# Slot attention's first iteration: keys' product ahead of the first query, values in two halves

## The chip, the cores and the metric

The kernel runs on all 8 NeuronCores of one Trainium2 chip. Each core works alone on 4 of the 32 sequences and holds all weights. The metric is the device time in microseconds of the slowest core. Before: a median of 202.82 us over 3 runs (202.52 to 203.0).

## The reference, cut to what matters

A stack of four pairs of layers on `x` of 32 sequences x 128 tokens x 128 features, each adding to `x` after a layer norm, with a context of 77 rows per sequence. The change touches one layer, the slot attention of the third pair:

```python
Pn = rmsnorm(P, input_norm_w)            # P: the context, 77 rows
k_proj = Pn @ Wk.T
v_proj = Pn @ Wv.T
for _ in range(3):
    sn = rmsnorm(slots, slot_norm_w)     # slots: the normalised x
    q_proj = sn @ Wq.T
    scores = einsum('bkd,bmd->bkm', q_proj, k_proj) * SCALE
    attn = softmax(scores, axis=-2)      # over the slots (tokens)
    attn = attn / (attn.sum(-1) + EPS)
    updates = einsum('bkm,bmd->bkd', attn, v_proj)
    slots = gru_cell(updates, slots, ...)
```

Keys and values are made once and used in all three iterations. Everything is float32.

## The kernel before

The program is written by hand, one instruction list per engine, tied by semaphores; each engine works its list strictly in order. The 4 sequences of a core are handled as two pairs (`u` or `g` 0 and 1). A pair has 2 x 128 = 256 columns. PSUM has 8 banks of 512 columns; in the slot phase pair `u` owns banks 4u to 4u+3, and `cols(0)` and `cols(1)` are the two halves of a bank.

The work around the change, in `SlotAttention` and `SlotsContext`:

- The phase before (mixture of experts) ends with the turns (transposes, `chip.turn`, L277) of pair 0's normalised input; ACT copies them out as the slots' state `slots_h` (L1939).
- PE then works the first iteration in the order of L1900 to L1930. `queries` (L1826) multiplies the state with the query weights, `mean_squares` (L1819) sums the squares for the rms norm, `hidden_new`, `hidden_r` and `hidden_z` (L1836, L1832, L1842) are the GRU's products with the state. `scores` (L1856) needs the keys `slots_kT` and the query copied by ACT (L1956). `spread_rms` (L1848) brings the rms factors, which POOL makes (L2161), into the scores' layout. `updates` (L1865) needs the values `slots_v` and the shares. `turn_updates`, `gate_r`, `gate_z`, `new_state` (L1873 to L1887) end the iteration.
- In the first iteration alone, PE also makes the keys (`make_k`, L1692, one product of 308 columns), the values (`make_v`, L1697, one product per sequence) and the turns of pair 1. All three stand between `hidden_new` of pair 0 and `scores` of pair 0.
- DVE multiplies scores and factors (`factors`, L2045), takes the minimum (L2051), and after ACT's exponentials (L1972) makes the shares (L2062). Pair 0 and pair 1 follow each other in this.
- ACT copies the keys (L1709, 308 columns), all values in one instruction (L1715, 512 columns) and pair 1's state (L1939), in this order, ahead of pair 0's scores.

The values' products lie in bank 5, where pair 1's query is also written; so PE waits for the values' copy ahead of the second query (L1912).

Of the kernel before, what the change touches and what calls it, by code (L numbers as in the profile page):

```python
# [63 lines left out]
def seq(j):  # L64

    return slice(j * TOK, (j + 1) * TOK)
# [25 lines left out]
def by_seq(ap):  # L92
    return ap.rearrange("p (b d) -> p b d", d=DIM)
# [1553 lines left out]
class SlotsContext:  # L1647


    SCALE = DIM ** -0.5  # L1650
    BANK, V_BANK = 4, 5

    def __init__(self, chip):
        self.chip, self.w = chip, chip.w["slots"]
# [37 lines left out]
        self.chip.nc.tensor.matmul(self.chip.bank[:, self.BANK, 0:KCOLS], self.w["w_k"],  # L1692
                                   self.unitT[:, :], start=True, stop=True).then_inc(self.made, 1)

    def make_v(self, pe):
        for j in range(SEQS):
            last = self.chip.nc.tensor.matmul(self.chip.bank[0:KEYS, self.V_BANK, seq(j)],  # L1697
                                              self.unitT[:, j * KEYS:(j + 1) * KEYS],
                                              self.w["w_v"], start=True, stop=True)
        last.then_inc(self.made, 1)  # L1700
# [8 lines left out]
        self.chip.nc.scalar.copy(self.kT[:, :], self.chip.bank[:, self.BANK, 0:KCOLS])\  # L1709
            .then_inc(self.taken, 1)  # L1710

    def take_v(self, act):
        act.wait_ge(self.made, 3)
        act.wait_ge(self.consts, 5)
        self.chip.nc.scalar.copy(self.v[0:KEYS, :, 0:DIM], by_seq(self.chip.bank[0:KEYS, self.V_BANK, :]))\  # L1715
            .then_inc(self.v_ready, 1)

    def fold(self, pool):
# [45 lines left out]
class SlotAttention(Phase):  # L1764
# [44 lines left out]
    def tensor(self, pe):  # L1809
# [13 lines left out]
        def queries(it, u):  # L1823

            pe.wait_ge(self.h_ready, nth(it, u))
            nc.tensor.matmul(bank(u, 1), w["w_q"], self.h[u][:, :], start=True, stop=True)\  # L1826
                .then_inc(self.q_made, 1)
# [69 lines left out]
        pe.wait_ge(ctx.folded, 3)  # L1897
        pe.wait_ge(ctx.consts, 5)
        for it in range(SLOT_ITERS):
            queries(it, 0)  # L1900
            mean_squares(it, 0)
            hidden_new(it, 0)
            if it == 0:
                ctx.make_k(pe)
                ctx.make_v(pe)
                chip.turn(pe, self.p, 1, TURN[1])
                pe.wait_ge(ctx.taken, 2)
            scores(it, 0)
            hidden_r(it, 0)
            spread_rms(it, 0)  # L1910
            if it == 0:
                pe.wait_ge(ctx.v_ready, 1)  # L1912
            queries(it, 1)
            mean_squares(it, 1)
            scores(it, 1)
            hidden_new(it, 1)
            spread_rms(it, 1)
            updates(it, 0)
            hidden_r(it, 1)
            hidden_z(it, 1)  # L1920
            hidden_z(it, 0)
            turn_updates(it, 0)
            updates(it, 1)
            gate_r(it, 0)
            gate_z(it, 0)
            new_state(it, 0)
            turn_updates(it, 1)
            gate_r(it, 1)
            gate_z(it, 1)
            new_state(it, 1)  # L1930
# [11 lines left out]
    def scalar(self, act):  # L1942
# [57 lines left out]
        for it in range(SLOT_ITERS):  # L2000
            square_h(it, 0)
            if it > 0:
                tanh_z(it - 1, 1)
            take_q(it, 0)
            if it == 0:
                take_hidden(it, 0)
                ctx.take_k(act)
                ctx.take_v(act)
            else:
                new_tanh(it - 1, 1)  # L2010
            if it == 0:
                self.take_turned(act, 1)
            take_scores(it, 0)
            square_h(it, 1)
            if it > 0:
                take_hidden(it, 0)
            take_q(it, 1)
            exps(it, 0)
            take_scores(it, 1)
            take_hidden(it, 1)  # L2020
            exps(it, 1)
            take_updates(it, 0)
            tanh_r(it, 0)
            tanh_z(it, 0)
            take_updates(it, 1)
            new_tanh(it, 0)
            tanh_r(it, 1)
# [901 lines left out]
```

## Time and profile before

| | |
|---|---|
| median of 3 runs | 202.82 us (202.52 to 203.0) |
| the profiled execution | 202.51 us |
| its span, first to last instruction | 200.7 us on core 0 (cores 200.4 to 200.7) |
| PE busy, share of the span | 183.5 us, 91% |
| DVE busy | 138.0 us, 69% |
| ACT busy | 107.3 us, 53% |
| POOL busy | 53.3 us, 27% |
| slot phase, from first query to the last turn | 124.0 to 165.3 us of the span |

The times in the trace count from the span's start. A float32 product shows as two instructions (x2), each with its own weight load (PEld). The end of a matmul is modelled and includes its way through the array, so that a row's length is longer than the time until the next may start; the chain of waits takes this out and gives each matmul the time from the end before it to its own.

### The profile page before, as it was taken

How to read it: one execution, taken by the hardware profiler on the slowest of the kernel's cores; microseconds unless marked ns; L12 is line 12 of the kernel's file. 1: busy time of each engine (PE TensorE's matmuls, PEld its weight loads, DVE VectorE, ACT ScalarE, POOL GpSimd, SP SyncE). 2: the span in 40 equal slices, each digit the busy share in tenths (PEclk: the TensorE clock that was granted, in tenths of full speed). 3: DMA queues.
4: the chain of work that ended last, by engine and by line, in shares of the span. 5: the costliest groups of instructions: out<-in, count | busy, mean ns of one | idle time of the engine just before them, and what ended most of it. 6: DMA issues, size and time to landing. Idle time of an engine off the chain costs nothing.

```text
span 200.7 us, 3504 instructions; the slowest of 8 cores (200.4 to 200.7 us)
## 1 busy us (share of the span) xinstructions
PE 183.5 (91%) x1132; PEld 146.6 (73%) x1132; DVE 138.0 (69%) x473; ACT 107.3 (53%) x288; POOL 53.3 (27%) x105
## 2 busy tenths in 40 slices
PE   8889998999999978999998998999989878998993
PEld 5568897878887857878875878877767665367772
DVE  2596677497678789987497985367666594966723
ACT  2566656835345854655586652747667441542241
POOL 8354361010003022654010011203103018361110
PEclk9999999999999999999999999999999999999998
DMA  5951997000000000000000000000000000000001
GB/s 94 288 179 23 319 306 235 12 0 0 0 3 0 2 2 3 0 0 2 3 0 0 2 3 0 0 0 3 0 0 2 2 3 0 0 0 0 5 0 52
DMA packets 4546, 7.74 MB, mean 39 GB/s; under 512 B 1763, under 2 KB 3555, under 8 KB 4144
## 3 DMA queue, kind: packets, MB, share of 16 engines
q1 hardware_dynamic: 4528, 7.52, 12.6%
q8 instruction: 9, 0.15, 0.3%
q14 instruction: 9, 0.07, 0.1%
HBM read 6.90 MB, written 0.26 MB: 36 GB/s over the span
## 4 chain that ended last, share of the span: by engine, by line
PE 64%; DVE 19%; ACT 5%; POOL 5%; issue 5%; POOLq 0%; DVEq 0%; ACTq 0%
PE bank L1116 7%; PE bank L1135 6%; PE bank L684 6%; PE bank L851 6%; PE bank L1493 4%; PE bank L821 3%; PE bank L1462 2%; PE bank L277 2%; PE bank L1126 2%; DVE xn L268 2%; PE bank L1856 2%; DVE head_below L706 2%; PE bank L1826 2%; DVE head_largest L711 2%; PE bank L1848 1%
## 5 line engine op out<-in xcount | busy, mean ns | idle before, releaser
L255 POOL TENSOR_TENSOR ln_shifted_var<-ln_mean_var,ln_eps 128x2 f32<-128x2 f32 x16 | 3.2, 202 | 72.1 <-DVE ln_mean_var L249 71.0
L1187 ACT ACTIVATE wide<-bank,w_tree_in 128x256 f32<-128x256 f32 (+1 forms) x32 | 13.5, 470 | 13.3 <-DVE tree_decide L1221 13.3
L951 ACT COPY head_powersT<-bank 128x384 f32<-128x384 f32 (+1 forms) x32 | 13.5, 433 | 12.5 <-PE bank L821 10.1
L684 PE MATMUL bank<-x_own_kT,head_qT 128*128 128x308 f32 x64 | 19.4, 427 | 0.9 <-DVE head_below L729 0.6
L851 PE MATMUL bank<-x_placed_v,head_powersT 128*128 128x36 f32 (+1 forms) x140 | 18.2, 269 | 0.0
L230 PE MATMUL bank<-idle 128*128 128x256 bf16 x120 | 17.3, 294 | 1.0 <-POOL rms_eps L377 1.0
L851 PEld LDWEIGHTS bank<-x_placed_v,head_powersT 128*128 128x128 f32 (+1 forms) x140 | 17.7, 191 | 0.4
L1116 PE MATMUL bank<-xnT,w_tree_in 128*128 128x256 f32 (+1 forms) x64 | 17.1, 384 | 0.0
L1135 PE MATMUL bank<-wide,w_tree_out 128*128 128x256 f32 (+1 forms) x64 | 16.5, 379 | 0.0
L230 PEld LDWEIGHTS bank<-idle 128*128 128x128 bf16 x120 | 12.6, 106 | 3.4 <-POOL rms_eps L377 1.0
L1232 DVE SCALAR_TENSOR_TENSOR wide<-bank,w_tree_in,wide 128x256 f32<-128x256 f32 (+1 forms) x32 | 14.1, 479 | 1.3 <-PE bank L1126 0.6
L821 PE MATMUL bank<-w_first,head_powers 128*128 128x128 f32 (+1 forms) x70 | 12.3, 280 | 2.0 <-issue 1.1
L684 PEld LDWEIGHTS bank<-x_own_kT,head_qT 128*128 128x128 f32 x64 | 11.1, 190 | 4.0 <-issue 1.2
L1116 PEld LDWEIGHTS bank<-xnT,w_tree_in 128*128 128x128 f32 (+1 forms) x64 | 11.4, 189 | 2.3 <-ACT wide L1187 1.0
L268 DVE TENSOR_SCALAR xn<-x_stream,ln_mean_var,ln_rstd 128x128 f32<-128x128 f32 x32 | 9.5, 341 | 4.6 <-POOL ln_rstd L260 4.6
L1135 PEld LDWEIGHTS bank<-wide,w_tree_out 128*128 128x128 f32 (+1 forms) x64 | 10.9, 190 | 1.0
L1221 DVE TENSOR_SCALAR tree_decide<-bank,w_tree_in 128x256 bf16<-128x256 f32 x16 | 7.7, 479 | 5.8 <-PE bank L1116 5.8
L821 PEld LDWEIGHTS bank<-w_first,head_powers 128*128 128x128 f32 (+1 forms) x70 | 8.4, 147 | 4.4 <-ACT head_powers L940 1.5
L260 POOL TENSOR_TENSOR ln_rstd<-ln_shifted_var,minus_half 128x2 f32<-128x2 f32 x16 | 11.2, 698 | 1.3
L940 ACT ACTIVATE head_powers<-head_below 128x616 f32<-128x616 f32 x14 | 10.1, 721 | 1.7 <-DVE head_below L722 1.0
L1462 PE MATMUL bank<-xnT,w_moe 128*128 128x256 f32 x36 | 9.9, 394 | 0.0
L725 DVE TENSOR_REDUCE head_largest<-bank 128x8 f32<-128x616 f32 x8 | 6.4, 798 | 5.1 <-PE bank L684 5.1
(280 smaller groups left out, 424.4 us busy)
## 6 DMA issues: line engine op xcount, KB each, us to landing
w_moe<-in_moe SPq DMA_DIRECT2D x1, 1184.0 KB, 10.5
w_tree_in<-in_tree_in SPq DMA_DIRECT2D x1, 1029.0 KB, 9.1
w_tree_out<-in_tree_out SPq DMA_DIRECT2D x1, 1024.0 KB, 5.4
w_gated<-in_gated SPq DMA_DIRECT2D x1, 776.0 KB, 12.2
w_slots<-in_slots SPq DMA_DIRECT2D x1, 580.0 KB, 6.9
w_masks<-in_masks SPq DMA_DIRECT2D x1, 335.8 KB, 9.5
w_x<-in_x SPq DMA_DIRECT2D x1, 323.5 KB, 5.6
x_stream<-in_x SPq DMA_DIRECT2D x2, 128.0 KB, 3.6
```

The source lines that it names most:

```text
L230: self.nc.tensor.matmul(self.bank[:, bank, cols(0)], self.idle[:, :], self.idle[:, 0:1].broadcast_to([128, PAIR * TOK]), start=True, stop= ...
L260: self.nc.gpsimd.tensor_tensor(out=self.rstd[:, seqs(g)], in0=self.shifted[:, seqs(g)], in1=self.minus_half[:, seqs(g)], op=ALU.pow).then_ ...
L268: last = self.nc.vector.tensor_scalar(self.xn[:, j, :], self.x[:, j, :], self.mean_var[:, j, 0:1], self.rstd[:, j:j + 1], ALU.subtract, AL ...
L684: last = chip.nc.tensor.matmul(chip.bank[:, self.SCORES + quad, 0:QUAD * KEYS], buf.qT[:, quad, seq(j)], self.context.own_kT[:, j, :, :] . ...
L821: last = nc.tensor.transpose(bank[0:m, self.TURNED + g, at * TOK:(at + 1) * TOK], powers[:, 128 * c:128 * c + m], chip.ident[:, :])
L851: last = nc.tensor.matmul(bank[:, self.SUMS, to:to + self.WIDTH].rearrange("p (h d) -> p h d", d=HEAD_DIM + 1), buf.powersT[0:m, part, at ...
L951: nc.scalar.copy(buf.powersT[:, q % QUADS, 0:size], bank[:, self.TURNED + g, 0:size])\
L1116: nc.tensor.matmul(bank[0:m, self.IN + k % self.IN_BANKS, cols(0)], w_in[:, at:at + m], chip.xnT[:, cols(g)], start=True, stop=True)\
L1135: nc.tensor.matmul(bank[:, self.OUT[g], cols(0)], w_out[0:m, t, c, :], self.masked[0:m, k % self.BUFFERS, cols(g)], start=(k % self.PER == ...
L1187: nc.scalar.activation(self.act_of[0:m, k % self.BUFFERS, cols(g)], bank[0:m, self.IN + k % self.IN_BANKS, cols(0)], ACT.Silu, bias=b_in[0 ...
L1232: nc.vector.scalar_tensor_tensor(out=self.masked[0:m, k % self.BUFFERS, cols(g)], in0=bank[0:m, self.COUNT + c, cols(0)], scalar=target[0: ...
L1462: nc.tensor.matmul(bank[:, self.up_bank(m), cols(0)], w["w_up"][:, self.order[n], :], chip.xnT[:, cols(g)], start=True, stop=True).then_in ...
```

## The change

Four things, all in the first slot iteration:

1. PE: `make_k` moves from behind `hidden_new` of pair 0 to the head of the iteration, ahead of the first query. ACT's copy of the keys moves with it.
2. PE: `make_v` and ACT's `take_v` are split by pair. The products of pair 0 go to the second half of bank 4, behind the scores of pair 0; those of pair 1 to the second half of bank 6, between `mean_squares` and `scores` of pair 1.
3. The turns of pair 1 move with the first half; behind them come the spread of pair 0, the second query and then `hidden_r` of pair 0 (before: `hidden_r`, spread, query).
4. The waits follow: the wait for the first values stands ahead of the second `mean_squares` (bank 4), that for the second ahead of pair 1's updates.

```diff
--- before.py
+++ after.py
@@ -1648,7 +1648,7 @@
 
 
     SCALE = DIM ** -0.5
-    BANK, V_BANK = 4, 5
+    BANK, V_BANKS = 4, (4, 6)
 
     def __init__(self, chip):
         self.chip, self.w = chip, chip.w["slots"]
@@ -1692,9 +1692,15 @@
         self.chip.nc.tensor.matmul(self.chip.bank[:, self.BANK, 0:KCOLS], self.w["w_k"],
                                    self.unitT[:, :], start=True, stop=True).then_inc(self.made, 1)
 
-    def make_v(self, pe):
-        for j in range(SEQS):
-            last = self.chip.nc.tensor.matmul(self.chip.bank[0:KEYS, self.V_BANK, seq(j)],
+    def v_out(self, u):
+        return self.chip.bank[0:KEYS, self.V_BANKS[u], cols(1)]
+
+
+    def make_v(self, pe, u):
+        if u == 0:
+            pe.wait_ge(self.taken, 2)
+        for a, j in enumerate(range(SEQS)[seqs(u)]):
+            last = self.chip.nc.tensor.matmul(self.v_out(u)[:, seq(a)],
                                               self.unitT[:, j * KEYS:(j + 1) * KEYS],
                                               self.w["w_v"], start=True, stop=True)
         last.then_inc(self.made, 1)
@@ -1709,10 +1715,10 @@
         self.chip.nc.scalar.copy(self.kT[:, :], self.chip.bank[:, self.BANK, 0:KCOLS])\
             .then_inc(self.taken, 1)
 
-    def take_v(self, act):
-        act.wait_ge(self.made, 3)
+    def take_v(self, act, u):
+        act.wait_ge(self.made, 3 + u)
         act.wait_ge(self.consts, 5)
-        self.chip.nc.scalar.copy(self.v[0:KEYS, :, 0:DIM], by_seq(self.chip.bank[0:KEYS, self.V_BANK, :]))\
+        self.chip.nc.scalar.copy(self.v[0:KEYS, seqs(u), 0:DIM], by_seq(self.v_out(u)))\
             .then_inc(self.v_ready, 1)
 
     def fold(self, pool):
@@ -1897,21 +1903,28 @@
         pe.wait_ge(ctx.folded, 3)
         pe.wait_ge(ctx.consts, 5)
         for it in range(SLOT_ITERS):
+            if it == 0:
+                ctx.make_k(pe)
             queries(it, 0)
             mean_squares(it, 0)
             hidden_new(it, 0)
             if it == 0:
-                ctx.make_k(pe)
-                ctx.make_v(pe)
-                chip.turn(pe, self.p, 1, TURN[1])
                 pe.wait_ge(ctx.taken, 2)
             scores(it, 0)
-            hidden_r(it, 0)
-            spread_rms(it, 0)
             if it == 0:
+                ctx.make_v(pe, 0)
+                chip.turn(pe, self.p, 1, TURN[1])
+                spread_rms(it, 0)
+                queries(it, 1)
+                hidden_r(it, 0)
                 pe.wait_ge(ctx.v_ready, 1)
-            queries(it, 1)
+            else:
+                hidden_r(it, 0)
+                spread_rms(it, 0)
+                queries(it, 1)
             mean_squares(it, 1)
+            if it == 0:
+                ctx.make_v(pe, 1)
             scores(it, 1)
             hidden_new(it, 1)
             spread_rms(it, 1)
@@ -1920,6 +1933,8 @@
             hidden_z(it, 1)
             hidden_z(it, 0)
             turn_updates(it, 0)
+            if it == 0:
+                pe.wait_ge(ctx.v_ready, 2)
             updates(it, 1)
             gate_r(it, 0)
             gate_z(it, 0)
@@ -2001,22 +2016,25 @@
             square_h(it, 0)
             if it > 0:
                 tanh_z(it - 1, 1)
+            else:
+                ctx.take_k(act)
             take_q(it, 0)
             if it == 0:
                 take_hidden(it, 0)
-                ctx.take_k(act)
-                ctx.take_v(act)
+                take_scores(it, 0)
+                ctx.take_v(act, 0)
+                self.take_turned(act, 1)
+                square_h(it, 1)
             else:
                 new_tanh(it - 1, 1)
-            if it == 0:
-                self.take_turned(act, 1)
-            take_scores(it, 0)
-            square_h(it, 1)
-            if it > 0:
+                take_scores(it, 0)
+                square_h(it, 1)
                 take_hidden(it, 0)
             take_q(it, 1)
             exps(it, 0)
             take_scores(it, 1)
+            if it == 0:
+                ctx.take_v(act, 1)
             take_hidden(it, 1)
             exps(it, 1)
             take_updates(it, 0)
```

PE, first iteration. L1826 is the query, L1819 the means, L1836 `hidden_new`, L1692 the keys' product, L1697 the values', L277 the turns, L1856 the scores, L1832 `hidden_r`, L1848 the spread. Before, from behind pair 0's first query on:

```order
L1819 MATMUL bank<-slots_mean_col,wide 128x1 x2
L1836 MATMUL bank<-slots_h,w_slots 128x256
L1692 MATMUL bank<-slots_ctx_unitT,w_slots 128x308
L1697 MATMUL bank<-w_slots,slots_ctx_unitT 77x128 x4
L277 MATMUL bank<-w_first,xn 128x128 x2
L1856 MATMUL bank<-wide,slots_kT 77x128 x2
L1832 MATMUL bank<-slots_h,w_slots 128x256
L1848 MATMUL bank<-w_first,slots_rms 77x128 x2
L1826 MATMUL bank<-slots_h,w_slots 128x256
```

The same of the changed kernel, from pair 0's query on (L1832 is now the query, L1825 the means, L1842 `hidden_new`, L1862 the scores, L1703 the values' product, L1854 the spread, L1838 `hidden_r`):

```order
L1832 MATMUL bank<-slots_h,w_slots 128x256
L1825 MATMUL bank<-slots_mean_col,wide 128x1 x2
L1842 MATMUL bank<-slots_h,w_slots 128x256
L1862 MATMUL bank<-wide,slots_kT 77x128 x2
L1703 MATMUL bank<-w_slots,slots_ctx_unitT 77x128 x2
L277 MATMUL bank<-w_first,xn 128x128 x2
L1854 MATMUL bank<-w_first,slots_rms 77x128 x2
L1832 MATMUL bank<-slots_h,w_slots 128x256
L1838 MATMUL bank<-slots_h,w_slots 128x256
L1825 MATMUL bank<-slots_mean_col,wide 128x1 x2
L1703 MATMUL bank<-w_slots,slots_ctx_unitT 77x128 x2
L1862 MATMUL bank<-wide,slots_kT 77x128 x2
```

Ahead of pair 0's scores the keys' and values' products and the turns are gone; two values' products and the turns stand behind them, the other two ahead of pair 1's scores.

ACT, the same place. Before, L1939 is the copy of the state, L1950 the square, L1956 the copy of the query, L1965 the half-hidden, L1709 and L1715 the copies of keys and values, L1961 of the scores:

```order
L1939 COPY slots_h<-bank 128x256
L1950 ACTIVATE wide<-slots_h 128x256
L1956 ACTIVATE wide<-bank 128x256
L1965 ACTIVATE slots_half_hidden<-bank,slots_half_b 128x256
L1709 COPY slots_kT<-bank 128x308
L1715 COPY slots_v<-bank 77x4x128
L1939 COPY slots_h<-bank 128x256
L1961 COPY slots_scores<-bank 77x256
```

After (L1954 state, L1965 square, L1715 keys, L1971 query, L1980 half-hidden, L1976 scores, L1721 values):

```order
L1954 COPY slots_h<-bank 128x256
L1965 ACTIVATE wide<-slots_h 128x256
L1715 COPY slots_kT<-bank 128x308
L1971 ACTIVATE wide<-bank 128x256
L1980 ACTIVATE slots_half_hidden<-bank,slots_half_b 128x256
L1976 COPY slots_scores<-bank 77x256
L1721 COPY slots_v<-bank 77x2x128
L1954 COPY slots_h<-bank 128x256
```

The keys' copy stands ahead of the query's; pair 0's scores ahead of the values' copy, which is half as long; the second values' copy comes later, behind pair 1's scores.

## Rows read from the trace of the kernel before

**Rows 1.** The page's head: span of the slowest core.

```profile
span 200.7 us, 3504 instructions; the slowest of 8 cores (200.4 to 200.7 us)
```

**Rows 2.** Busy time by stretch, core 0: PE, PEld, DVE, ACT, POOL; then PE clock.

```profile
122.90:129.40 6.50, 5.82 (x42) 5.00 (x40) 2.67 (x13) 3.88 (x10) 1.56 (x3) 1.00 0.00 0
129.40:136.30 6.90, 6.08 (x34) 4.69 (x34) 4.12 (x15) 4.04 (x15) 1.09 (x2) 1.00 0.00 0
```

**Rows 3.** The chain that ended last: start, us, what (PE from end to end).

```profile
125.58 0.52 PE bank L1692 x2
...
126.10 0.87 PE bank L1697 x8
...
126.98 0.22 PE bank L277 x2
...
127.19 0.44 PE bank L1856 x4
...
127.63 0.43 PE bank L1832 x2
...
128.50 0.45 PE bank L1826 x2
...
131.13 0.43 DVE slots_scores L2045
...
132.04 0.89 ACT slots_powers L1972 x4
...
133.62 0.71 PE bank L1865 x4
```

**Rows 4.** Timeline, start of the slot phase: start, us, engine, line, operation, [idle].

```profile
123.09 0.38 PE L277 MATMUL bank<-w_first,xn 128*128 128x128 f32 x2
...
123.50 0.37 ACT L1939 COPY slots_h<-bank 128x256 f32<-128x256 f32 x1 [4.41 <-PE bank L277]
...
124.02 0.67 PE L1826 MATMUL bank<-slots_h,w_slots 128*128 128x256 f32 x2 [0.55 <-ACT slots_h L1939]
...
124.73 0.38 ACT L1956 ACTIVATE wide<-bank 128x256 f32<-128x256 f32 x1 [0.34 <-PE bank L1826]
...
124.91 0.68 PE L1836 MATMUL bank<-slots_h,w_slots 128*128 128x256 f32 x2
...
125.62 0.47 ACT L1965 ACTIVATE slots_half_hidden<-bank,slots_half_b 128x256 f32<-128x256 f32 x1 [0.51 <-PE bank L1836]
```

**Rows 5.** Timeline: pair 1's normalised input, state copy, and the copy behind it.

```profile
125.60 0.60 DVE L268 TENSOR_SCALAR xn<-x_stream,ln_mean_var,ln_rstd 128x128 f32<-128x128 f32 x2 [0.36 <-POOL ln_rstd L260]
...
127.50 0.37 ACT L1939 COPY slots_h<-bank 128x256 f32<-128x256 f32 x1
...
127.76 0.38 ACT L1961 COPY slots_scores<-bank 77x256 f32<-77x256 f32 x1
```

**Rows 6.** Timeline: means of pair 1, and a product behind a wait.

```profile
128.77 0.50 PE L1819 MATMUL bank<-slots_mean_col,wide 128*128 128x1 f32 x4
...
136.31 0.70 PE L1879 MATMUL bank<-slots_update,w_slots 128*128 128x256 f32 x2 [0.46 <-ACT slots_update L1979]
```

**Rows 7.** Timeline: POOL's power and the spread of pair 1.

```profile
129.62 0.69 POOL L2161 TENSOR_TENSOR slots_rms<-slots_energy,minus_half 128x2 f32<-128x2 f32 x1 [3.38 <-DVE slots_energy L2038]
...
130.37 0.66 PE L1848 MATMUL bank<-w_first,slots_rms 128*77 128x128 f32 x4
```

**Rows 8.** Timeline: DVE's shares of pair 0.

```profile
130.62 0.42 DVE L2062 TENSOR_TENSOR slots_powers<-slots_powers,slots_total 77x256 f32<-77x256 f32 x1
```

**Rows 9.** Timeline: spread and factors of pair 0.

```profile
127.90 0.60 PE L1848 MATMUL bank<-w_first,slots_rms 128*77 128x128 f32 x4
...
128.61 0.42 DVE L2045 TENSOR_TENSOR slots_scores<-slots_scores,bank 77x256 f32<-77x256 f32 x1 [2.40 <-PE bank L1848]
```

**Rows 10.** Timeline, third iteration: factors of pair 1.

```profile
155.84 0.42 DVE L2045 TENSOR_TENSOR slots_scores<-slots_scores,bank 77x256 f32<-77x256 f32 x1 [0.45 <-PE bank L1848]
```

**Rows 11.** Busy time by stretch, the kernel's end, core 0.

```profile
196.00:200.00 4.00, 1.32 (x12) 1.13 (x11) 1.69 (x4) 0.38 (x1) 0.00 (x0) 0.92 0.23 66
```

## The prediction

> **What bounds the kernel now.** I read the page first: one core runs 200.7 us from first to last instruction [rows 1], and the profiled execution took 202.51 us, so 1.81 us lie around the span and are taken as fixed. Then the busy time by stage. In the first slot iteration TensorE (PE) is busy 5.82 of 6.50 us and then 6.08 of 6.90, at a granted clock of 1.00 [rows 2]. ScalarE (ACT) has 3.88 and 4.04, VectorE (DVE) 2.67 and 4.12. PE is the fullest engine but not full. Which of its waits matter is only seen in the chain of waits [rows 3]. The reader should see there that the chain first runs through PE alone: keys' product 0.52, values' product 0.87, the turn of pair 1 0.22, scores 0.44, half of the reset gate 0.43, the spread of pair 0 (four pieces like the scores, 0.44), the second query 0.45. Then comes pair 1's softmax: factors on DVE at 131.13, exponentials on ACT at 132.04, updates on PE at 133.62, and from there everything behind. So what the change is worth is how much earlier pair 1's factors start. Pair 0's own softmax starts earlier too, but its update is not what the end hangs on: PE, in its own order, waits for pair 1's shares at 133.62.
>
> **The change part by part.** PE's times in rows 3 run from end to end. I go on the same way.
>
> *Keys' product first.* The turns of pair 0 start at 123.09 and take 0.22 of PE's time, so PE is free from about 123.31; the first query starts only at 124.02, behind ACT's copy of pair 0's state (123.50 to 123.87) [rows 4]. The product needs 0.52 [rows 3] and fits in (123.31 + 0.52 = 123.83). Its inputs are old: before, the query's wait on the folded weights and the constants was already ended by that copy alone. So 0.52 us leave the path. If the cover were gone (product starting 0.2 later) the query would be 0.01 late. ACT's copy of the keys now stands behind the square of pair 0, before the copy of the query, which started at 124.73 after 0.34 us of idleness [rows 4]. Copies of this size follow each other at 0.26 us (127.50 and 127.76 [rows 5]); with 308 columns that is about 0.32, so it ends inside that gap. The query's copy stays at 124.73 to 125.11.
>
> *Scores of pair 0 ahead of the values, values in halves.* PE's half of the GRU, `hidden_new`, ends at 125.59 (124.91 + 0.68) [rows 4]. Now the ends are: scores 125.59 + 0.44 = 126.03; values of pair 0, half of 0.87, 126.47; turn of pair 1, 0.22, 126.69. The turn needs pair 1's normalised input, ready at 126.20 (125.60 + 0.60) [rows 5]; its start is about 126.30, so it is covered by 0.1. Before, the turn ended at 127.19. The spread for pair 0 ends at 127.13 instead of 128.50 (127.90 + 0.60 [rows 9]).
>
> *ACT between them.* Half-hidden at 125.62 as before [rows 4]; scores' copy at 126.07; values' copy, waiting for 126.47, at 126.50; pair 1's state copy 0.26 behind it, 126.77 to 127.14. Before it stood at 127.50 [rows 5]. That is 0.73 earlier.
>
> *The wait that comes instead.* PE is through with the spread's work at about 126.96 and the second query now stands next in its order: it waits for that copy, until 127.14 + 0.06 = 127.20 (the lag of PE behind POOL's 130.31 in [rows 7]). A 256-column product behind a wait takes 0.70 [rows 6]. So the query ends at 127.90. Queued behind it on PE are the reset gate's half of pair 0, means, values of pair 1, scores, `hidden_new` and the spread of pair 1; DVE's factors and POOL's power of pair 1 wait for those.
>
> *PE from there.* 127.90 + 0.43 (reset half) = 128.33; means of squares, which no row prices as PE's time alone: its row lasts 0.50, it ended 0.32 after the query's end (128.95 to 129.27) [rows 3, 6], and I take 0.40 between these: 128.73; values of pair 1, 0.44: 129.17; scores 0.44: 129.61; `hidden_new` 0.43: 130.04; spread 0.44: 130.48. The spread needs POOL's power: in before that started 0.85 after the means' start (128.77, 129.62) and took 0.69 [rows 7]. With the means starting at about 128.17 it is ready near 129.71; the spread starts at 130.48 - 0.60 = 129.88. Covered by 0.11, the lag of 0.06 taken off. The scores need the second query's copy, ready about 128.3, and start at 129.0: the 0.22 us that PE waited there before is now filled with values' work.
>
> *Sum.* Before, the spread of pair 1 ended at 131.03 (130.37 + 0.66) [rows 7], DVE was busy with pair 0's shares until 131.04 [rows 8], and factors started at 131.13. After, DVE is free near 129.7: spread of pair 0 ends 127.13, factors start 0.11 later (128.50 to 128.61 [rows 9]), the exponentials 0.91 behind them (131.13 to 132.04), and the updates may start 1.58 behind those (132.04 to 133.62) [rows 3]: 129.73. So factors of pair 1 start at 130.48 + 0.11 = 130.59, **0.54 us earlier**. ACT's second values' copy falls between 129.9 and 130.3, while the exponentials of pair 1 start at about 131.5. It costs nothing, and would need to be over 1 us late to count. PE's updates of pair 0 start behind the spread, at about 130.3 instead of 131.09, and leave PE free before pair 1's shares at 133.08 (before: 133.62). From there the order is the old one in all three iterations, so I carry 0.54 to the end. The other two iterations have no changed instruction, and no data transfer waits in this stage.
>
> *Bounds.* The means' price moves the sum by 0.08 up or 0.10 down. If ACT's copies follow each other at their length of 0.37 and not at 0.26, state copy and factors come 0.11 later. On the good side POOL is the limit: its power would let the spread start at 129.77 and, behind a wait, end 0.66 later, so the factors start at 130.54, a gain of 0.59; with the means' 0.08 alone it would be 0.62. On the bad side both add up: 0.54 - 0.10 - 0.11 = 0.33. The mechanism gives 0.33 to 0.62.
>
> *More instructions.* The change adds one copy on ACT and moves instructions on both engines' streams by a place. One row shows that a place can cost: the third iteration's factors of pair 1 start at 155.84 after 0.45 us of idleness [rows 10], although the spread before them had the same length as in the others; in the first iteration the same step stood 0.09 behind the shares. I call it a stall tied to the place in the stream; DVE's stream is unchanged and should keep it. The Trainium skill ("Runtime: NRT & Kernel Launch", Instruction fetch mechanics) says that engines take their instructions in blocks of 256 and that crossing a boundary is mostly hidden; by that rule a shifted stream would cost nothing here, and the row shows a stall that is not hidden, though it does not show that a block boundary is the cause.
>
> **Forecast.** The profiled execution would take 202.51 - 0.54 = 201.97; that execution lies 0.31 below the median of the runs, 202.82, so I forecast 202.82 - 0.54 = 202.28.
>
> **The rivals.**
> - *A stall of the size of rows 10 lands on ACT's or PE's part of the chain.* For it: both streams are shifted, and 0.45 - 0.05 = 0.40 is a seen price. Against: none of the rows of ACT and PE in this stage shows one. It gives -0.54 + 0.40 = -0.14: 202.68.
> - *The second query waits longer than I say.* It now stands ahead of work that needs nothing from pair 1 (reset half of pair 0). Each 0.1 us by which the state copy is late goes straight to the factors. At a start of 127.74 the whole gain is gone. For it: the copy stands behind three ACT instructions that each wait for PE. Against: both what it waits for (the turn's end, 126.69) and what stands ahead of it (126.77) come at nearly the same time, and both are moved by PE alone. With most of the gain gone, 0.1 left: 202.72.
> - *Slower: PE's clock falls.* A new hole of about 0.2 us opens ahead of the second query. The stage is at 1.00 with 0.68 us of idleness in 6.50 [rows 2]; the only late stretch below, 0.92 in 196 to 200, has PE busy 1.32 of 4 us [rows 11]. If the clock fell from 2.4 to 1.2 GHz in this stage, each microsecond of PE's work on the chain would take two; past 0.54 us of such work the kernel is slower, and the 3.0 us of PE's work from the second query to the spread (0.43 + 0.43 + 0.40 + 0.44 + 0.44 + 0.43 + 0.44) would make it 202.82 - 0.54 + 3.0 = 205.3. Against: the new order leaves less idleness in total, not more.
>
> **How the numbers follow.** Forecast 0.72, stall 0.10, late query 0.12, clock 0.06. A measurement of this kernel tells about 0.2%, 0.41 us, from no change. Inside the forecast's 0.33 to 0.62 I put five parts of six over 0.41: 0.60 faster. The rest of it, 0.12, with the stall and the late query gives 0.34 for no change. Slower is the clock, 0.06. The range takes the forecast's bounds with the spread of medians (about 0.2) and reaches over the first two rivals: 201.9 to 202.75.
>
> **What would show it.** In the profile after: the keys' product between the turns and the first query, the query still about 0.15 behind ACT's copy; the state copy of pair 1 0.7 earlier; a wait on PE of about 0.2 ahead of the second query, ended by ACT; no wait ahead of pair 1's scores; no POOL wait ahead of pair 1's spread; factors of pair 1 0.54 earlier, and the same distance to every later stage. The forecast is wrong if a wait over 0.3 stands ahead of the second query, if the factors come closer to 131.13 than 0.4, or if a later stage gives the lead back.

## The result, and the profile after

| | before | after |
|---|---|---|
| median of 19 runs each | 202.65 us | 202.15 us (201.88 to 202.57) |
| ratio of after to before, with 95% interval | | 0.9975 (0.9969 to 0.9982) |
| the profiled execution | 202.51 us | 202.18 us |
| its span on the slowest core | 200.7 us (core 0) | 200.4 us (core 6) |
| spans of the cores | 200.4 to 200.7 us | 200.0 to 200.4 us |

The change makes the kernel 0.50 us faster: 0.25%, and the interval lies outside of "no change". The forecast was 0.54 us. As a time it was 202.28 us, taken from a median before of 202.82 over 3 executions; over 19 that median is 202.65, so the two times (202.28 and 202.15) are further apart than the two gains.

The page's line of busy times, after:

```profile
PE 183.9 (92%) x1132; PEld 146.7 (73%) x1132; DVE 138.0 (69%) x473; ACT 107.4 (54%) x289; POOL 53.6 (27%) x105
```

The same two stretches as in [rows 2] (columns: PE, PEld, DVE, ACT, POOL, PE clock, DMA share, GB/s):

```profile
122.90:129.40 6.50, 6.45 (x46) 5.35 (x45) 2.90 (x13) 4.46 (x14) 1.71 (x4) 1.00 0.00 0
...
129.40:136.30 6.90, 5.75 (x36) 4.67 (x35) 4.14 (x13) 3.71 (x12) 0.96 (x2) 1.00 0.00 0
```

PE is busy 6.45 of 6.50 us in the first stretch (5.82 before) and 5.75 of 6.90 in the second (6.08 before): work has moved forward. The clock stays at 1.00, as in [rows 2].

The slowest core of after is core 6, where the slot phase starts 0.33 us later in the span than on core 0 of before (turns of pair 0 at 123.42 and 123.09). So from here on every time is counted from the start of the turns of pair 0, which stand ahead of all that was changed, and written with a plus sign. The timeline of after, for the steps of the prediction (L1832 query, L1842 `hidden_new`, L1862 scores, L1854 spread, L1954 and L1721 ACT's copies of the state and of the values, L2063 factors, L2080 shares, L1871 updates):

```profile
123.42 0.38 PE L277 MATMUL bank<-w_first,xn 128*128 128x128 f32 x2
...
123.64 0.68 PE L1692 MATMUL bank<-slots_ctx_unitT,w_slots 128*128 128x308 f32 x2
...
123.84 0.37 ACT L1954 COPY slots_h<-bank 128x256 f32<-128x256 f32 x1 [4.41 <-PE bank L277]
...
124.26 0.70 PE L1832 MATMUL bank<-slots_h,w_slots 128*128 128x256 f32 x2
...
125.24 0.68 PE L1842 MATMUL bank<-slots_h,w_slots 128*128 128x256 f32 x2
...
126.63 0.41 PE L277 MATMUL bank<-w_first,xn 128*128 128x128 f32 x2
...
126.83 0.37 ACT L1721 COPY slots_v<-bank 77x256 f32<-77x256 f32 x1
...
127.09 0.37 ACT L1954 COPY slots_h<-bank 128x256 f32<-128x256 f32 x1
...
127.52 0.70 PE L1832 MATMUL bank<-slots_h,w_slots 128*128 128x256 f32 x2
...
129.26 0.70 POOL L2179 TENSOR_TENSOR slots_rms<-slots_energy,minus_half 128x2 f32<-128x2 f32 x1 [2.68 <-DVE slots_energy L2056]
...
130.20 0.60 PE L1854 MATMUL bank<-w_first,slots_rms 128*77 128x128 f32 x4
...
130.90 0.42 DVE L2063 TENSOR_TENSOR slots_scores<-slots_scores,bank 77x256 f32<-77x256 f32 x1 [0.85 <-PE bank L1854]
...
132.92 0.42 DVE L2080 TENSOR_TENSOR slots_powers<-slots_powers,slots_total 77x256 f32<-77x256 f32 x1
...
133.48 0.68 PE L1871 MATMUL bank<-slots_v,slots_powers 78*128 78x129 f32 x4 [0.68 <-DVE slots_powers L2080]
```

The reader should see: the keys' product starts at 123.64, when the turns have taken their 0.22, and nothing behind it is late for that. `hidden_new` starts at +1.82 in both kernels (125.24 here, 124.91 in [rows 4]). The state copy of pair 1 is at +3.67 instead of +4.41 [rows 5]. The second query stands behind it (127.46 to 127.52) and takes 0.70. Pair 1's spread starts at 130.20, its power having been ready at 129.96. The factors are at +7.48 instead of +8.04: 0.56 earlier. The updates are at +10.06 instead of +10.53: 0.47 earlier.

The chain of waits of after, PE from end to end, where [rows 3] had keys, values, turn, scores, reset half, spread and query:

```profile
127.52 0.70 PE bank L1832 x2
...
128.22 0.43 PE bank L1838 x2
...
128.65 0.34 PE bank L1825 x4
...
128.99 0.50 PE bank L1703 x4
...
129.49 0.44 PE bank L1862 x4
...
129.93 0.43 PE bank L1842 x2
...
130.36 0.45 PE bank L1854 x4
```

The chain now enters PE at the second query and runs through reset half, means, second values, scores, `hidden_new` and spread. That is the row of work that the prediction named.

| start, from pair 0's turns | before | after | difference |
|---|---|---|---|
| factors of pair 0 | +5.52 | +4.16 | -1.36 |
| factors of pair 1, first iteration | +8.04 | +7.48 | -0.56 |
| updates of pair 1, first iteration | +10.53 | +10.06 | -0.47 |
| updates of pair 1, second iteration | +22.71 | +22.21 | -0.50 |
| updates of pair 1, third iteration | +35.25 | +34.74 | -0.51 |
| first turn of the next phase | +44.10 | +43.59 | -0.51 |

The 1.36 us of pair 0 are nowhere in the end; pair 1's half microsecond is all of it, and it is kept through two further iterations. This is so on all eight cores, not only on the slowest: pair 1's factors stand at +8.04 or +8.05 before and at +7.48 after, its updates of the third iteration at +35.22 to +35.25 and at +34.73 or +34.74.

### The profile page after: what moved, and what is told of

Read it like the earlier page. It is cut to its first block, busy times and chain, and to the rows that moved or that the text cites. A ratio compares the mean times of both kernels' runs of the same rounds, so it can differ in the third digit from the quotient of the medians.

```text
span 200.4 us, 3507 instructions; the slowest of 8 cores (200.0 to 200.4 us)
## 1 busy us (share of the span) xinstructions
PE 183.9 (92%) x1132; PEld 146.7 (73%) x1132; DVE 138.0 (69%) x473; ACT 107.4 (54%) x289; POOL 53.6 (27%) x105
## 4 chain that ended last, share of the span: by engine, by line
PE 63%; DVE 18%; ACT 5%; issue 4%; POOL 3%; DMA 3%; SPq 1%; POOLq 0%; DVEq 0%; ACTq 0%
PE bank L1116 7%; PE bank L1135 6%; PE bank L684 6%; PE bank L851 6%; PE bank L1493 4%; PE bank L821 3%; DMA w_rest<-in_rest 3%; PE bank L1462 2%; PE bank L1126 2%; PE bank L277 2%; PE bank L1832 2%; DVE head_below L706 2%; DVE head_largest L711 2%; PE bank L1862 2%; DVE xn L268 2%
## 5 line engine op out<-in xcount | busy, mean ns | idle before, releaser
L230 PE MATMUL bank<-idle 128*128 128x256 bf16 x120 | 17.8, 300 | 1.0 <-POOL rms_eps L377 1.0
```

Of the source, the lines that this page charges most:

```text
L230: self.nc.tensor.matmul(self.bank[:, bank, cols(0)], self.idle[:, :], self.idle[:, 0:1].broadcast_to([128, PAIR * TOK]), start=True, stop= ...
```

## The experiments

All were timed in five rounds beside the kernel before. In the experiments on PE's order Theory A is the prediction's: what counts is the work that stands on PE ahead of pair 1's spread. In late_wait_moved and extra_wait it is one on the lag behind a wait. The table gives the median of the kernel and its ratio to the kernel before; positions are from pair 0's turns.

| kernel | median, us | ratio (95%) | factors 1 | updates 1 | updates 1, 2nd iteration |
|---|---|---|---|---|---|
| full_again | 202.22 | 0.9983 (0.9974 to 0.9992) | +7.48 | +10.06 | +22.20 |
| keys_only | 202.22 | 0.9980 (0.9971 to 0.9989) | +7.55 | +10.03 | +22.21 |
| values_only | 203.39 | 1.0044 (1.0030 to 1.0058) | +8.74 | +11.31 | +23.45 |
| late_wait_moved | 202.06 | 0.9978 (0.9969 to 0.9987) | +7.48 | +9.97 | +22.14 |
| extra_wait | 202.16 | 0.9975 (0.9965 to 0.9984) | +7.48 | +10.06 | +22.21 |
| reset_in_hole | 202.00 | 0.9963 (0.9952 to 0.9975) | +7.17 | +9.75 | +21.89 |
| both_mends | 201.71 | 0.9959 (0.9946 to 0.9972) | +7.18 | +9.67 | +21.85 |
| values_in_hole | 201.69 | 0.9949 (0.9936 to 0.9963) | +7.05 | +9.53 | +21.71 |
| values_in_hole_2 | 201.63 | 0.9940 (0.9927 to 0.9954) | +7.05 | +9.53 | +21.71 |
| keys_reset_late | 201.82 | 0.9952 (0.9938 to 0.9966) | +7.30 | +9.79 | +21.97 |
| reset_late_always | 201.81 | 0.9949 (0.9935 to 0.9962) | +7.05 | +9.53 | +21.66 |

The medians of the kernel before in the three groups were 202.67, 202.72 and 202.74. The times separate steps of 0.3 us. The positions separate smaller ones: the eight cores of one execution agree within 0.02 in the first iteration and within 0.03 in the second.

### full_again

The changed kernel, unedited. 

> The changed kernel once more, as the yardstick for the others in the same company. Both theories: about 0.50 us under the kernel before, the distance already measured; from the start of pair 0's turns, pair 1's factors at +7.48 us, its updates at +10.06, those of the second iteration at +22.21 (before: +8.04, +10.53, +22.71).

Measured: +7.48, +10.06, +22.20, 0.45 us under the kernel before. The yardstick stands.

### keys_only: which part brings the gain

Only the keys' product and its copy are moved:

```diff
+            if it == 0:
+                ctx.make_k(pe)
             queries(it, 0)
             mean_squares(it, 0)
             hidden_new(it, 0)
             if it == 0:
-                ctx.make_k(pe)
                 ctx.make_v(pe)
...
+            else:
+                ctx.take_k(act)
             take_q(it, 0)
             if it == 0:
                 take_hidden(it, 0)
-                ctx.take_k(act)
                 ctx.take_v(act)
```

> Only the keys' product and ACT's copy of the keys are moved ahead; values stay in one piece of four products and one copy, and the order behind the turns stays the old one. Theory A (the gain is the 0.52 us of keys' product that leave PE's chain, plus 0.09 because the first query then waits on one semaphore and not on three; the split of the values only changes what stands beside what): pair 1's factors at +7.43, 0.61 earlier than before, nothing given back at the updates, 0.6 us faster than before, 0.1 faster than the full change. Theory B (keys and split values bring about half each): 0.25 us faster than before. Theory C (POOL's power of pair 1 then ends last ahead of the spread, as in the kernel before, so the lead is lost): under 0.1 us.

Measured: the same median as the full change and the same distance in the second iteration. Theory B falls: this part alone brings all. Theory A's number was 0.12 too good: the factors are at +7.55. The timeline of keys_only, end of the chain:

```profile
127.95 0.60 PE L1826 MATMUL bank<-slots_h,w_slots 128*128 128x256 f32 x2
...
129.23 0.69 POOL L2163 TENSOR_TENSOR slots_rms<-slots_energy,minus_half 128x2 f32<-128x2 f32 x1 [2.88 <-DVE slots_energy L2040]
...
129.98 0.66 PE L1848 MATMUL bank<-w_first,slots_rms 128*77 128x128 f32 x4
...
130.23 0.42 DVE L2064 TENSOR_TENSOR slots_powers<-slots_powers,slots_total 77x256 f32<-77x256 f32 x1
...
130.75 0.42 DVE L2047 TENSOR_TENSOR slots_scores<-slots_scores,bank 77x256 f32<-77x256 f32 x1
```

The second query has no wait here; but the spread starts only at 129.98, behind POOL's power (129.23 + 0.69 = 129.92), and the shares of pair 0 keep DVE until 130.65. So theory C's two bounds of before are there, 0.49 earlier than before, since POOL's power and the shares hang on PE's work too. Of the 0.12 that are missing, 0.09 are the first query's earlier start, which goes no further than `hidden_new` (extra_wait shows why). The other 0.03 are at the turns of pair 1: pair 1's normalised input is ready at 126.31, and their weight load stands 0.05 behind it.

### values_only: the other part alone

The full change with `make_k` behind `hidden_new` of pair 0 and `take_k` behind `take_hidden`:

```diff
-            if it == 0:
-                ctx.make_k(pe)
             queries(it, 0)
             mean_squares(it, 0)
             hidden_new(it, 0)
             if it == 0:
+                ctx.make_k(pe)
                 pe.wait_ge(ctx.taken, 2)
...
-            else:
-                ctx.take_k(act)
             take_q(it, 0)
             if it == 0:
                 take_hidden(it, 0)
+                ctx.take_k(act)
                 take_scores(it, 0)
```

> Values split, turns, second query and waits as in the full change, but the keys' product stays behind hidden_new of pair 0, and ACT's copy of the keys behind the half-hidden. Theory A: the scores of pair 0 now wait for the keys' copy in the open (product ends at +3.01, copy at +3.46, scores from +3.5), everything behind is late by it: pair 1's factors at +8.71, 0.67 later than before, 0.7 us slower. Theory B: about 0.25 us faster than before.

Measured: 0.72 us slower, factors 0.70 later than before. The timeline of values_only:

```profile
126.41 0.42 ACT L1715 COPY slots_kT<-bank 128x308 f32<-128x308 f32 x1
...
126.88 0.66 PE L1862 MATMUL bank<-wide,slots_kT 128*77 128x128 f32 x4 [0.51 <-ACT slots_kT L1715]
```

The scores stand 0.05 behind the keys' copy with 0.51 us of idleness ahead of them: the cover that the values' product had given to this copy is gone. The split needs the moved keys; the moved keys do not need the split.

### late_wait_moved: the 0.09 us lost between factors and updates

```diff
             updates(it, 0)
+            if it == 0:
+                pe.wait_ge(ctx.v_ready, 2)
             hidden_r(it, 1)
...
-            if it == 0:
-                pe.wait_ge(ctx.v_ready, 2)
             updates(it, 1)
```

> The full change, with the wait for the second values' copy moved from pair 1's updates to hidden_r of pair 1, two products ahead, where it is long fulfilled. Theory A (a matmul with two semaphores to wait for starts 0.14 us behind the last of them, one with a single one 0.05): the lag between the shares' end and pair 1's updates falls from 0.14 to 0.05, updates at +9.97, 0.09 us faster than the full change. Rival (the lag is the hole in front, or chance of the cores): it stays at 0.14 and the time is that of the full change.

In PE's order four steps lie between the new place and the old one, and not two: `hidden_r` and `hidden_z` of pair 1, `hidden_z` and the turned updates of pair 0.

Measured: updates at +9.97. Its timeline, shares and updates of pair 1:

```profile
132.65 0.42 DVE L2080 TENSOR_TENSOR slots_powers<-slots_powers,slots_total 77x256 f32<-77x256 f32 x1
...
133.13 0.71 PE L1871 MATMUL bank<-slots_v,slots_powers 78*128 78x129 f32 x4 [0.59 <-DVE slots_powers L2080]
```

The lag is 133.13 - 133.07 = 0.06, against 133.48 - 133.34 = 0.14 in the rows of after above, where the same product also waits for the values. All eight cores show it: 0.05 or 0.06 here, 0.14 or 0.15 in after. 0.07 of it is kept in the second iteration (+22.14 against +22.21); the product itself takes 0.71 here and 0.68 in after, which is about the rest. The medians, 202.06 and 202.22, agree but could not show it by themselves.

### extra_wait: the same at a place off the path

```diff
                 ctx.make_k(pe)
+                pe.wait_ge(ctx.consts, 5)
             queries(it, 0)
```

> The full change with one more wait ahead of the first query, on the constants' semaphore, which has been fulfilled for a long time. Theory A (two semaphores on one matmul cost 0.09 us of lag, though one is old): the first query starts 0.14 behind ACT's copy instead of 0.05, all behind it is 0.09 later, 0.09 slower than the full change. Rival (a fulfilled wait costs nothing): lag 0.05, no difference.

Timeline of extra_wait, state copy, first query, weight load of the means (PEld L1825) and `hidden_new` of pair 0:

```profile
123.33 0.38 PE L277 MATMUL bank<-w_first,xn 128*128 128x128 f32 x2
...
123.75 0.37 ACT L1955 COPY slots_h<-bank 128x256 f32<-128x256 f32 x1 [4.41 <-PE bank L277]
...
124.26 0.67 PE L1832 MATMUL bank<-slots_h,w_slots 128*128 128x256 f32 x2
...
124.68 0.52 PEld L1825 LDWEIGHTS bank<-slots_mean_col,wide 128*128 128x128 f32 x4
...
125.15 0.68 PE L1842 MATMUL bank<-slots_h,w_slots 128*128 128x256 f32 x2
```

and of full_again:

```profile
123.29 0.38 PE L277 MATMUL bank<-w_first,xn 128*128 128x128 f32 x2
...
123.70 0.37 ACT L1954 COPY slots_h<-bank 128x256 f32<-128x256 f32 x1 [4.41 <-PE bank L277]
...
124.13 0.70 PE L1832 MATMUL bank<-slots_h,w_slots 128*128 128x256 f32 x2
...
124.64 0.52 PEld L1825 LDWEIGHTS bank<-slots_mean_col,wide 128*128 128x128 f32 x4 [0.21 <-ACT wide L1965]
...
125.11 0.68 PE L1842 MATMUL bank<-slots_h,w_slots 128*128 128x256 f32 x2
```

Half of theory A holds: the query starts 0.14 behind the copy (124.12 to 124.26) instead of 0.06 (124.07 to 124.13). The other half falls: `hidden_new` is at +1.82 in both, and everything behind at the same place. Between them stand the means of squares, which wait for ACT's square of the same state: their weight load stands at +1.35 in both, 0.05 behind the square. That wait, not the query, carries the chain.

### reset_in_hole and both_mends: the wait that came instead

```diff
                 spread_rms(it, 0)
-                queries(it, 1)
                 hidden_r(it, 0)
+                queries(it, 1)
```

> The full change with the reset gate's half of pair 0 (hidden_r) put between the spread of pair 0 and the second query, where PE idles 0.28 us for ACT's state copy. Theory A (the second query's wait is the loss left in the chain): the product's 0.43 fill the hole, the query starts 0.22 later but without a wait, the means start 0.32 earlier; pair 1's factors at +7.16 instead of +7.48, 0.3 us faster than the full change. Rival (POOL's power or DVE's shares of pair 0 then end last): factors at +7.40 or later, under 0.1 us gained.

```profile
127.66 0.60 PE L1838 MATMUL bank<-slots_h,w_slots 128*128 128x256 f32 x2
...
128.09 0.59 PE L1832 MATMUL bank<-slots_h,w_slots 128*128 128x256 f32 x2
...
130.94 0.42 DVE L2063 TENSOR_TENSOR slots_scores<-slots_scores,bank 77x256 f32<-77x256 f32 x1 [0.42 <-PE bank L1854]
```

The reset half (L1838) fills the hole, the query (L1832) starts without a wait, and the factors come at +7.17, as said. both_mends has this and the moved wait. 

> hidden_r in the hole and the late wait moved. Theory A: the two add up, 0.4 us faster than the full change, 0.9 faster than the kernel before. Rival: only one of them shows.

Measured: updates at +9.67 instead of +10.06, 0.35 to 0.39 at every later step. The two add up.

### values_in_hole: what bounds next

The moved wait, and in the first iteration alone:

```diff
                 spread_rms(it, 0)
+                ctx.make_v(pe, 1)
                 queries(it, 1)
-                hidden_r(it, 0)
...
             mean_squares(it, 1)
-            if it == 0:
-                ctx.make_v(pe, 1)
-            scores(it, 1)
-            hidden_new(it, 1)
+            if it == 0:
+                hidden_new(it, 1)
+                scores(it, 1)
+            else:
+                scores(it, 1)
+                hidden_new(it, 1)
             spread_rms(it, 1)
             updates(it, 0)
+            if it == 0:
+                hidden_r(it, 0)
```

> The late wait moved; the second values' products in the hole ahead of the second query, hidden_r of pair 0 behind pair 0's updates, and hidden_new of pair 1 ahead of its scores, all in the first iteration. Theory A: PE has only query, means, hidden_new, scores and spread of pair 1 between the hole and the factors; POOL's power of pair 1 then ends last: factors at +7.0 to +7.1, 0.5 us faster than the full change. Rival (ACT is the bound: the second query's copy and the exponentials of pair 0 stand in one queue, and the scores of pair 1 wait for it): factors at +7.16 or later, no gain over the kernel with hidden_r in the hole.

```profile
129.05 0.69 POOL L2183 TENSOR_TENSOR slots_rms<-slots_energy,minus_half 128x2 f32<-128x2 f32 x1 [2.38 <-DVE slots_energy L2060]
...
129.79 0.66 PE L1854 MATMUL bank<-w_first,slots_rms 128*77 128x128 f32 x4
...
130.56 0.42 DVE L2067 TENSOR_TENSOR slots_scores<-slots_scores,bank 77x256 f32<-77x256 f32 x1 [0.30 <-PE bank L1854]
```

POOL's power ends at 129.74, the spread stands 0.05 behind it, and the factors come at +7.05. POOL is the bound now, as theory A said. This is the fastest order found, 1.0 us under the kernel before; the repetition gave the same positions. It is so by the positions (the next phase starts at +43.10, against +43.23 in both_mends); the medians of the two, 201.69 and 201.71, are not told apart. 

> The same kernel as values_in_hole, as the yardstick beside the next two. Pair 1's factors at +7.05 us from pair 0's turns, updates +9.53, those of the second iteration +21.71, of the third +34.24; 1.0 us under the kernel before.

### keys_reset_late: is the split worth anything?

keys_only, with the reset half of pair 0 moved in the first iteration:

```diff
             scores(it, 0)
-            hidden_r(it, 0)
+            if it > 0:
+                hidden_r(it, 0)
             spread_rms(it, 0)
...
             updates(it, 0)
+            if it == 0:
+                hidden_r(it, 0)
```

> keys_only (values in one piece) with one more edit: the reset gate's half of pair 0 leaves its place between scores and spread of pair 0 in the first iteration and goes behind pair 0's updates. Theory A (what counts is the work that stands on PE ahead of pair 1's spread; the split of the values is not needed): everything from the spread of pair 0 on is 0.43 earlier, pair 1's factors at +7.12 instead of +7.55, 0.4 us faster than keys_only, within 0.1 of values_in_hole. Rival (the 512-column copy of the values then holds back pair 1's state copy, so that the split is worth its place): the second query waits on PE, factors at +7.3 or later.

```profile
126.66 0.58 ACT L1715 COPY slots_v<-bank 77x512 f32<-77x512 f32 x1 [0.40 <-PE bank L1697]
...
127.14 0.37 ACT L1943 COPY slots_h<-bank 128x256 f32<-128x256 f32 x1
...
127.41 0.38 ACT L1965 COPY slots_scores<-bank 77x256 f32<-77x256 f32 x1
...
127.66 0.67 PE L1826 MATMUL bank<-slots_h,w_slots 128*128 128x256 f32 x2
...
127.84 0.42 DVE L2050 TENSOR_TENSOR slots_scores<-slots_scores,bank 77x256 f32<-77x256 f32 x1 [1.48 <-ACT slots_scores L1965]
```

Here the rival was right: factors at +7.30, 0.25 later than in values_in_hole. PE waits for the state copy (127.51 to 127.66), and DVE for the scores' copy, which stands behind the values' 512-column copy and the state's (1.48 us of idleness, ended by ACT). The state copy starts 0.48 behind the start of the values' copy (126.66 to 127.14); behind the half as long copy in after it is 0.26 (126.83 to 127.09). And the query starts 0.15 behind the state copy and not 0.05, as it also waits for the values. So the split is worth nothing as long as PE is full ahead of the second query, and with the order that it allows it is worth 0.25 us once PE is not. The two kernels compared here also differ in where `hidden_new` and the second values' products stand, so the 0.25 was not measured for the split alone. By the medians, 201.82 and 201.63, it would not be seen.

### reset_late_always: the same edit in every iteration

values_in_hole with `hidden_r` of pair 0 behind `updates` of pair 0 in all three iterations:

```diff
             else:
-                hidden_r(it, 0)
                 spread_rms(it, 0)
                 queries(it, 1)
...
             updates(it, 0)
-            if it == 0:
-                hidden_r(it, 0)
+            hidden_r(it, 0)
```

> values_in_hole with the reset gate's half of pair 0 behind pair 0's updates in the second and third iteration too. There the second query stands 0.06 behind the new state at best, 0.25 earlier than now, and POOL's power of pair 0 bounds the spread of pair 0 0.1 earlier than now. Theory A: each of the two iterations 0.2 to 0.25 shorter, 0.4 us faster than values_in_hole. Rival (four products in a row behind the updates make pair 0's turned updates late, which then hold the reset gate): under 0.1 per iteration.

```profile
144.04 1.03 PE L1848 MATMUL bank<-slots_h,w_slots 128*128 128x256 f32 x4
...
144.91 0.38 PE L1879 MATMUL bank<-w_first,slots_mixed 128*128 128x128 f32 x2
...
145.16 0.71 PE L1871 MATMUL bank<-slots_v,slots_powers 78*128 78x129 f32 x4
...
145.33 0.37 ACT L1996 COPY slots_update<-bank 128x256 f32<-128x256 f32 x1 [0.87 <-PE bank L1879]
...
145.75 0.70 PE L1885 MATMUL bank<-slots_update,w_slots 128*128 128x256 f32 x2
```

Theory A fails and the rival was right: pair 1's updates of the second iteration come 0.05 us earlier (+21.66 against +21.71 in values_in_hole_2), those of the third 0.05 later (+34.28 against +34.23). With four products (L1838 and L1848) in a row behind the updates, pair 0's turned updates (L1879) come at 144.91 and ACT's copy ends at 145.70; the reset gate L1885 stands 0.05 behind it, with 0.70 for the product. In values_in_hole_2 that gate has no wait; by the chain of waits it ends there at +22.86, here at +22.95. Work pushed to later met the next wait.

## Why the prediction was right, step by step

- **Keys' product.** Predicted 123.31 to 123.83 in before's time, that is +0.22; measured +0.22. It hid behind ACT's state copy. keys_only shows that this step alone moves pair 1's factors by 0.49 and the later iterations by 0.50.
- **The first query unmoved at 124.02, +0.93.** Missed, without a consequence: it starts at +0.84, 0.05 behind the copy instead of 0.15, since its old waits now stand at the keys' product. `hidden_new` is at +1.82 all the same, because the means wait for ACT's square. extra_wait shows both halves.
- **Turn of pair 1 and state copy.** Predicted +3.21 and +3.68 (126.30 and 126.77); measured +3.21 and +3.67. The turn's cover of 0.1 was thinner than I said: its input is ready at 126.54 and its weight load starts at 126.59, 0.05 behind it.
- **The wait in exchange.** Second query predicted at +4.11, ended by ACT, with 0.24 of PE's idleness; measured +4.10 with 0.28 ahead of its weight load. reset_in_hole shows that it was on the path: filling it is worth 0.3.
- **PE from there.** The means' price was open between 0.32 and 0.50; I took 0.40 and 0.44 for the values. The chain gives 0.34 and 0.50, the same sum. Spread's end predicted +7.39, measured +7.38 (130.80). POOL's cover was 0.24 (129.96 to 130.20) where I had 0.17 before the lag.
- **Factors of pair 1.** Predicted +7.50, measured +7.48. The 0.62 at the top of the range of gains was too high by the prediction's own terms, since POOL's power, as it says itself, lets no more than 0.59 through.
- **Updates of pair 1, predicted at 133.08, +9.99.** This step failed by 0.07: measured +10.06. I moved the factors' lead to the updates as if nothing had changed there, but the change had put a second wait on this product, and it started 0.14 behind the shares instead of 0.05. late_wait_moved takes the loss away. Of the factors' 0.56, 0.47 are left at this product's start and 0.50 at its end, because it takes 0.68 instead of 0.71 ([rows 3] and the timeline of after). That the total came within 0.04 of the forecast owes something to luck: the factors gained 0.02 more than I said, against this loss.
- **From there the old order.** -0.50 in the second iteration, -0.51 in the third and at the next phase. The stall of [rows 10] is still there, the same length at the same instruction (155.84 - 123.09 = 32.75 before, 155.68 - 123.42 = 32.26 after):

```profile
155.68 0.42 DVE L2063 TENSOR_TENSOR slots_scores<-slots_scores,bank 77x256 f32<-77x256 f32 x1 [0.45 <-PE bank L1854]
```

It stayed with DVE's unchanged stream. Its price was put at 0.40; against the same step in the first iteration, which stands 0.09 behind the shares, it is 0.45 - 0.09 = 0.36. The first rival, such a stall on ACT or PE, is in none of the rows above. The Trainium skill ("Runtime: NRT & Kernel Launch", Instruction fetch mechanics) says that crossing a block's boundary is mostly hidden. For ACT and PE the trace agrees with that: with their streams shifted, the lead of 0.50 at the second iteration's updates is still 0.51 at the next phase. Whether DVE's stall is such a crossing was not tried. The second rival (late query) and the third (clock) did not come: query at +4.10, clock 1.00.
- **The profiled execution, predicted at 201.97.** Measured 202.18, a gain of 0.33 and not 0.54. The two executions were not alike ahead of the change: on the slowest core of after the slot phase began 0.33 later in the span, as said above. Counted from pair 0's turns the gain is 0.51. Why cores begin the phase up to 0.5 apart was not looked into.
- **What the sum did not say.** It credited the whole change. The experiments divide it: the keys alone give all of the gain, the split gives 0.07 at the factors (+7.48 against +7.55) and takes it back at the updates (+10.06 against +10.03). With the late wait moved the 0.07 stays: +22.14 against +22.21 in the second iteration.

## What to carry to other kernels

Find the last of the parallel chains (here pair 1's) and count only what stands ahead of it on the engine that it waits for; the 1.36 us won by pair 0 were worth nothing. An independent product is best put where the engine already waits for another, and the copy that follows it then needs its own cover. When an order is changed, look for waits that now fall together on one instruction of the path, and put the older one on an earlier instruction.

## What was not expected of the hardware

- A product with two waits, of which one was already fulfilled, started 0.14 or 0.15 us behind the end of the instruction that it still waited for, and with that wait alone 0.05 or 0.06. This is so on all eight cores (late_wait_moved against after; extra_wait against full_again; the first query of before, which has three waits, against that of after; also 0.15 in keys_reset_late, where state's and values' wait stand together). But the scores of values_only, which wait for query and keys, started 0.05 behind the keys' copy, the one that came last there; so it is not the number of waits alone. In the slow cases the fulfilled wait is written first in the program and the late one last; in values_only the late one, on the keys, is written first. Whether this order decides was not tried by itself.
- One DVE instruction, the factors of pair 1 in the third iteration, starts 0.45 us behind the shares ahead of it, where the same step is 0.09 in the first iteration: a stall of 0.36, in the kernel before and in the changed one, on all eight cores. The cause is open.
